# A small gate network moved from f32 to split fp32r products and one chunk later in a software-pipelined TensorE kernel

**Trace summary.** The page is one execution under the profiler, slowest core; times in us unless marked ns, Lnnn a source line. Parts: engine busy times, 40 slices in busy tenths (PEclk is TensorE's granted clock), DMA queues, the critical chain, the costliest instruction groups (busy, mean ns, idle before and its releaser), DMA issues.

```text
span 216.7 us, 5150 instructions
## 1 busy us (share of the span) xinstructions
PE 210.6 (97%) x1369; PEld 185.8 (86%) x1369; DVE 142.2 (66%) x481; ACT 123.7 (57%) x317; POOL 53.3 (25%) x85
## 2 busy tenths in 40 slices
PE   7889999999999999999999999999999999999995
PEld 3568988998899988998899988998899988998884
DVE  4554972888539853888639863688639864475474
ACT  2456745667546764667545764576546764536453
POOL 2046002350051403341060502432060602041000
PEclk9999999999999999999999999999999999999999
DMA  4999990603069701796049801795039511304101
GB/s 119 342 401 371 326 358 29 244 9 41 2 188 352 190 3 48 251 377 50 0 152 346 212 15 48 248 375 55 0 107 378 131 14 40 108 5 45 46 5 48
DMA packets 18368, 32.95 MB, mean 152 GB/s; under 512 B 2794, under 2 KB 4082, under 8 KB 18354
## 3 DMA queue, kind: packets, MB, share of 16 engines
q1 hardware_dynamic: 15856, 28.59, 37.2%
q0 software_dynamic: 1920, 3.94, 11.4%
q10 hardware_dynamic: 578, 0.26, 0.4%
HBM read 30.68 MB, written 2.10 MB: 151 GB/s over the span
## 4 chain that ended last, share of the span: by engine, by line
PE 93%; DMA 2%; SPq 2%; issue 1%; DVE 0%; ACT 0%; DVEq 0%
PE hb L948 14%; PE ab L998 13%; PE hb L984 7%; PE hb L985 7%; PE hb L983 7%; PE ab L1006 6%; PE ab L1005 6%; PE ab L1007 6%; PE kb L1067 3%; PE kb L1054 3%; PE fb L942 3%; PE fb L934 2%; DMA xt_in<-in_xt 2%; PE kb L1041 2%; PE kb L1060 1%; PE fb L923 1%
## 5 line engine op out<-in xcount | busy, mean ns | idle before, releaser
L694 DVE SCALAR_TENSOR_TENSOR h_lo<-hb,h_hi 128x512 fp32r<-128x512 f32 x64 | 43.1, 686 | 19.8 <-ACT h_hi L443 19.7
L443 ACT ACTIVATE h_hi<-hb 128x512 fp32r<-128x512 f32 x64 | 37.4, 595 | 24.0 <-PE hb L985 23.1
L998 PEld LDWEIGHTS ab<-h_sel,wo_in 128*128 128x128 f32 x256 | 32.8, 191 | 2.1
L998 PE MATMUL ab<-h_sel,wo_in 128*128 128x128 f32 x256 | 33.7, 275 | 0.0
L948 PE MATMUL hb<-x2t,wi_in 128*128 128x128 f32 x256 | 33.2, 280 | 0.0
L948 PEld LDWEIGHTS hb<-x2t,wi_in 128*128 128x128 f32 x256 | 30.9, 192 | 0.7
L373 POOL TENSOR_TENSOR x2l<-x2t,x2h 128x512 fp32r<-128x512 f32 x8 | 10.5, 1314 | 75.7 <-ACT x2h L436 75.7
L983 PE MATMUL hb<-x2h,swi_h 128*128 128x512 f32 x64 | 28.4, 444 | 0.0
L1005 PE MATMUL ab<-h_hi,swo_h 128*128 128x512 f32 x60 | 25.5, 424 | 0.0
L984 PE MATMUL hb<-x2l,swi_h 128*128 128x512 f32 x64 | 25.4, 396 | 0.0
L985 PE MATMUL hb<-x2h,swi_l 128*128 128x512 f32 x64 | 25.3, 396 | 0.0
(11 more groups left out here) (198 smaller groups left out, 371.2 us busy)
## 6 DMA issues: line engine op xcount, KB each, us to landing
wi_in<-in_wi SPq DMA_DIRECT2D x32, 256.0 KB, 3.8
wo_in<-in_wo SPq DMA_DIRECT2D x32, 256.0 KB, 5.1
x_in<-in_x SPq DMA_DIRECT2D x8, 256.0 KB, 6.0
kt<-in_sidet SPq DMA_DIRECT2D x8, 256.0 KB, 5.6
side_in<-in_side SPq DMA_DIRECT2D x8, 256.0 KB, 5.8
emb_in<-in_embed POOLq DMA_DIRECT2D x32, 64.0 KB, 3.4
xt_in<-in_xt SPq DMA_DIRECT2D x7, 256.0 KB, 5.9
wsub<-in_subj_wt POOLq DMA_DIRECT2D x28, 64.0 KB, 3.6
```

The costliest lines, as they stand in the source:

```text
L443: nc.scalar.activation(dst, flat(hb[c % NH]), ACT.Relu).then_inc(h_sb, 1)
L694: nc.vector.scalar_tensor_tensor(out=h_lo[c % NH][:], in0=flat(hb[c % NH]), scalar=0.0, in1=h_hi[c % NH][:].bitcast(F32), op0=ALU.max, op1 ...
L998: m = nc.tensor.matmul(acc[:, b, :], wo_in[g.p][:, b, k, :], h_sel[c % NH][:, b, :], start=k == 0 and b == 0, stop=k == FC - 1, skip_group ...
```

**Old kernel.**

| what | before |
|---|---|
| time, median of 3 runs | 220.1 us (220.04 to 222.46) |
| profiled execution: time, span | 218.76 us, 216.7 us |
| TensorE (PE) busy | 210.6 us, 97% of the span |
| weight loads (PEld) busy | 185.8 us, 86% |
| VectorE (DVE) busy | 142.2 us, 66% |
| ScalarE (ACT) busy | 123.7 us, 57% |
| chain that ended last, share of PE | 93% |
| granted TensorE clock | 1.0 in the whole run |
| one weight load of an expert, f32 (L948), mean | 192 ns |
| one weight load of a shared expert, fp32r (L985), mean | 188 ns |

**Computes.**

```python
def _dense(x, wi_, wo_):
    return jax.nn.relu(x @ wi_) @ wo_
s0 = _dense(x, swi[0], swo[0])          # two shared experts
s1 = _dense(x, swi[1], swo[1])
h = jax.nn.relu(jnp.einsum('bsd,bdf->bsf', x, wi[type_label]))
eo = jnp.einsum('bsf,bfd->bsd', h, wo[type_label])   # the selected expert
gate_in = jnp.concatenate([eo[:, 0], s0[:, 0], s1[:, 0]], axis=-1)   # token 0 only
w = jax.nn.softmax(jax.nn.relu(gate_in @ g1) @ g2, axis=-1)
return eo * w[:, 0] + s0 * w[:, 1] + s1 * w[:, 2]
```

**Patch.** All groups but the last get a gate in split fp32r. ScalarE rounds token 0 of the three expert outputs to a high part and VectorE takes the low part; g1 is split once, in the first step. `gate1` becomes nine fp32r passes of 4 columns instead of three f32 matmuls, `gate2` becomes two fp32r passes instead of one f32 matmul, and VectorE splits `gprod` between the two. On TensorE the two products move from c = 0 and 1 to c = 1 and 2, the scores of the attention from c = 6 to 7, and the transposes of its weights at c = 10 behind the pooled product. On ScalarE and VectorE the softmax steps of the gate and of the attention move along. On VectorE `gate2`, `low_xt`, `gate3` and the shares keep their order.

```diff
--- before.py
+++ after.py
@@ -101,6 +101,10 @@
         g1_sb = gate_sb[:, 0:EX * D].rearrange("p (e d) -> p e d", e=EX)
         g2_sb = gate_sb[:, EX * D:EX * D + EX]
 
+        g1_h = sb("g1_h", [128, EX, D], F32R)
+        g1_l = sb("g1_l", [128, EX, D], F32R)
+        ones_r = sb("ones_r", [128, 128], F32R)
+
         x_in = [sb(f"x_in{p}", [128, GS, D]) for p in range(2)]
         xt_in = [sb(f"xt_in{p}", [128, GS, S]) for p in range(2)]
         wsub = [sb(f"wsub{p}", [128, GS, D]) for p in range(2)]
@@ -134,7 +138,11 @@
         h_lo = [sb(f"h_lo{i}", [128, N], F32R) for i in range(NH)]
         eo = sb("eo", [128, EX, GS, S])
 
+        eo0_h = sb("eo0_h", [128, EX, GS], F32R)
+        eo0_l = sb("eo0_l", [128, EX, GS], F32R)
         gprod = sb("gprod", [128, GS, EX])
+        gprod_h = sb("gprod_h", [128, GS, EX], F32R)
+        gprod_l = sb("gprod_l", [128, GS, EX], F32R)
         gnmax = sb("gnmax", [128, GS])
         gsh = sb("gsh", [128, GS, EX])
         gexp = sb("gexp", [128, GS, EX])
@@ -187,6 +195,8 @@
         g1_ps, gprod_sb, g2_ps, gnmax_sb, gsh_sb, gexp_sb, gsum_sb, grec_sb, gw_sb, x3_sb = (
             sem(n) for n in ("g1_ps", "gprod_sb", "g2_ps", "gnmax_sb", "gsh_sb", "gexp_sb", "gsum_sb", "grec_sb",
                              "gw_sb", "x3_sb"))
+        gate_set, eo0h_sb, eo0l_sb, gprodh_sb, gprodl_sb = (
+            sem(n) for n in ("gate_set", "eo0h_sb", "eo0l_sb", "gprodh_sb", "gprodl_sb"))
         qt_sb, at_ps, nmax2_sb, p2_sb, rec2_sb, p2n_sb, p2t_ps, p2t_sb, pv_ps, out_rdy = (
             sem(n) for n in ("qt_sb", "at_ps", "nmax2_sb", "p2_sb", "rec2_sb", "p2n_sb", "p2t_ps", "p2t_sb",
                              "pv_ps", "out_rdy"))
@@ -447,6 +457,12 @@
                 if not g.first:
                     act.wait_ge(x3_sb, EX * GS * g.n)
                 nc.scalar.copy(eo[:, e].rearrange("p b s -> p (b s)"), flat(acc_of(g, e))).then_inc(eo_sb, 1)
+
+            def token0_high(g):
+
+                act.wait_ge(g1_ps, g.n)
+                act.wait_ge(eo_sb, EX * (g.n + 1))
+                nc.scalar.activation(eo0_h[:], eo[:, :, :, 0], ACT.Identity).then_inc(eo0h_sb, 1)
 
             def expert_out_early(g):
                 e, acc = EX - 1, acc_of(g, EX - 1)
@@ -513,6 +529,8 @@
                     if gf is not None:
                         if c == 0 and not gf.fresh:
                             high_xt(gf)
+                        if c == 2 and gb_ is not None:
+                            gate(gb_)
                         if c == 2 and not gf.fresh:
                             tanh(gf)
                         if c == 4:
@@ -520,15 +538,18 @@
                         if c == 9:
                             copy_pnt(gf)
                     if gb_ is not None:
-                        if c == 1:
+                        if c == 2 and gf is None:
                             gate(gb_)
-                        if c == 7:
+                        if c == 8:
                             exp2(gb_)
                         if c == 10:
                             copy_p2t(gb_)
                     if c == 3 and gm.first:
                         act.wait_ge(ld_swo, 16)
                         nc.scalar.activation(swo_h[:], swo_in[:], ACT.Identity).then_inc(sw_hi, 1)
+                    if c == 8 and gm.first:
+                        act.wait_ge(ld_gate, 16)
+                        nc.scalar.activation(g1_h[:], g1_sb, ACT.Identity).then_inc(gate_set, 1)
                     if c == 6:
                         expert_out(gm, 0)
                     if c == 11:
@@ -539,6 +560,7 @@
                     expert_out_early(gm)
                 else:
                     expert_out(gm, EX - 1)
+                    token0_high(gm)
 
             def back(g):
                 gate(g)
@@ -694,6 +716,23 @@
                 nc.vector.scalar_tensor_tensor(out=h_lo[c % NH][:], in0=flat(hb[c % NH]), scalar=0.0,
                                                in1=h_hi[c % NH][:].bitcast(F32), op0=ALU.max,
                                                op1=ALU.subtract).then_inc(hl_sb, 1)
+
+            def split_gate():
+                nc.vector.tensor_copy(ones_r[:], ones[:]).then_inc(gate_set, 1)
+                dve.wait_ge(gate_set, 2)
+                nc.vector.tensor_tensor(g1_l[:], g1_sb, g1_h[:].bitcast(F32), ALU.subtract).then_inc(gate_set, 1)
+
+            def token0_low(g):
+                dve.wait_ge(eo0h_sb, g.n + 1)
+                nc.vector.tensor_tensor(eo0_l[:], eo[:, :, :, 0], eo0_h[:].bitcast(F32),
+                                        ALU.subtract).then_inc(eo0l_sb, 1)
+
+            def split_gprod(g):
+                dve.wait_ge(gprod_sb, g.n + 1)
+                nc.vector.tensor_copy(gprod_h[:], gprod[:]).then_inc(gprodh_sb, 1)
+                dve.wait_ge(gprodh_sb, g.n + 1)
+                nc.vector.tensor_tensor(gprod_l[:], gprod[:], gprod_h[:].bitcast(F32),
+                                        ALU.subtract).then_inc(gprodl_sb, 1)
 
             def gate1(g):
                 dve.wait_ge(g1_ps, g.n + 1)
@@ -813,9 +852,12 @@
                         hidden_low(gm, c)
                     if c == 0:
                         if gb_ is not None:
-                            gate1(gb_)
+                            token0_low(gb_)
                         if gf is not None:
                             make_masks(gf)
+                        if gb_ is not None:
+                            gate1(gb_)
+                            split_gprod(gb_)
                     if c == 1:
                         if gb_ is not None:
                             gate2(gb_)
@@ -834,17 +876,19 @@
                             max1(gf)
                     if c == 4 and gf is not None:
                         norm1(gf)
-                    if c == 6 and gb_ is not None:
+                    if c == 7 and gb_ is not None:
                         max2(gb_)
                     if c == 7 and gf is not None:
                         subject_sum(gf)
-                    if c == 8 and gb_ is not None:
+                    if c == 9 and gb_ is not None:
                         norm2(gb_)
                     if c == 10 and gf is not None:
                         add_bias(gf)
                     if c == 7 and gm.first:
                         split_w1()
                         stacked_v()
+                    if c == 9 and gm.first:
+                        split_gate()
                 if gb_ is not None:
                     result(gb_)
 
@@ -1027,17 +1071,29 @@
                 elif k == FC - 1:
                     m.then_inc(early_ps, 1)
 
+            def gate1_split(g):
+                pe.wait_ge(out_rdy, GS * (g.n + 1))
+                pe.wait_ge(eo0l_sb, g.n + 1)
+                into = gate_bank(g)[:, 0, 0:GS]
+                for e in range(EX):
+                    nc.tensor.matmul(into, g1_h[:, e, :], eo0_h[:, e, :], start=e == 0, stop=False)
+                    nc.tensor.matmul(into, g1_h[:, e, :], eo0_l[:, e, :], start=False, stop=False)
+                    m = nc.tensor.matmul(into, g1_l[:, e, :], eo0_h[:, e, :], start=False, stop=e == EX - 1)
+                m.then_inc(g1_ps, 1)
+
+            def gate2_split(g):
+                pe.wait_ge(gprodl_sb, g.n + 1)
+                into = gate_bank(g)[:, 1, 0:GS * EX]
+                nc.tensor.matmul(into, ones_r[:], gprod_h[:].rearrange("p b e -> p (b e)"), start=True, stop=False)
+                nc.tensor.matmul(into, ones_r[:], gprod_l[:].rearrange("p b e -> p (b e)"),
+                                 start=False, stop=True).then_inc(g2_ps, 1)
+
             def gate1(g):
-                if last(g):
-                    pe.wait_ge(eo_sb, EX * g.n + EX - 1)
-                else:
-                    pe.wait_ge(out_rdy, GS * (g.n + 1))
+
+                pe.wait_ge(eo_sb, EX * g.n + EX - 1)
                 for e in range(EX):
-                    if last(g):
-                        if e == EX - 1:
-                            pe.wait_ge(token0_sb, 1)
-                    else:
-                        pe.wait_ge(eo_sb, EX * g.n + e + 1)
+                    if e == EX - 1:
+                        pe.wait_ge(token0_sb, 1)
                     m = nc.tensor.matmul(gate_bank(g)[:, 0, 0:GS], g1_sb[:, e, :], eo[:, e, :, 0],
                                          start=e == 0, stop=e == EX - 1)
                 m.then_inc(g1_ps, 1)
@@ -1099,11 +1155,11 @@
                     if c < CH:
                         hid(gm, c)
                     if gb_ is not None:
-                        if c == 0:
-                            gate1(gb_)
                         if c == 1:
-                            gate2(gb_)
-                        if c == 6:
+                            gate1_split(gb_)
+                        if c == 2:
+                            gate2_split(gb_)
+                        if c == 7:
                             scores2(gb_)
                         if c == 11:
```

(8 more changed lines are left out.)

**Forecast.** TensorE was taken to bound the kernel. Six steps growing 1.05 us each (6.3 us) plus 0.3 us for the step without front work gave 6.6 us, shaded a little to 226.0 us, range 221.8 to 228.5.

**Effect.** Run time went up by 4.5%.

The changed kernel takes 229.22 us (median of 4 runs, 227.87 to 230.71) against 220.07 us (4 runs): the ratio is 1.0449, 95% interval 1.0383 to 1.0514, so 9.15 us lie between the two medians. The ratio and its interval stand for a loss of 8.4 to 11.3 us. Some runs of a kernel fall in a slower state: ratios and intervals, and every time given with the experiments, are from the fast runs alone. The direction was forecast; the size was not: 226.0 us were expected and 228.5 us was the top of the range.

What follows compares the result with a forecast made beforehand.

Steps and rivals of the forecast that it cites:

- TensorE bounds the kernel: Whole run: TensorE has hardly an idle moment and carries the chain of waits, so lengthening its in-order program lengthens the run.
- The gate's passes cost 0.107 us each: Gate on TensorE: weight loads set the pace, so eleven passes instead of eight add about 0.32 us in each of seven steps.
- The product that needs the low part of xt: Front work on TensorE: gate2 comes 0.88 us nearer to this product on VectorE, so TensorE waits some 0.3 us.
- The scores product: Front work on TensorE: later shares delay the stacked tanh, so it begins near 94.3 instead of 93.22; step grows about 1.05 us.
- The transposes behind the pooled product: Attention on TensorE: moved there, they leave about 1.2 us for the copy of p2t, just enough.
- The step without front work: The one step of seven lacking front work: 0.3 us added.
- The sum was then shaded: Total of 6.6 us: shaded a little, since part of the shifts may be absorbed, giving 226.0 us.

**Why the prediction was right in its direction and too small.**

The main cause of the 9.15 us is waits that the later place makes, and not the passes that the split adds. A step grew by 1.29 us, from 24.69 to 25.98; 0.32 us of it are the three added passes and 0.97 us come from waits. With the place of gate and attention changed and the gate kept in f32, the same waits were there, a step took 25.65 us and the kernel 6.25 us more than before. With three of the four waits taken away by order alone, and all split passes kept, a step took 25.00 us and the kernel was 3.6 us slower than before, ratio 1.0161.

Two of the four waits come with the gate itself: its later results hold up VectorE, and with it the low part of xt and the stacked tanh, which TensorE needs for the front part. The other two come with the attention, which was shifted along: its transposes stand too close ahead of the product that needs their copy, and in the last step its normalised weights are late.

That does not make the split cheap. With the split gate at its old place none of the four waits was there, but TensorE waited 0.51 us a step for the low part of token 0, and the kernel was 6.35 us slower than before (ratio 1.0276). The later place removes that wait and creates others that are larger. So either half of the change costs some 6.3 us by itself, and both together 9.15.

- TensorE bounds the kernel and any length added to its program lengthens the run: right. Six steps grew by 1.29 us on average and the last by 1.33, 9.1 us in all.
- The gate's passes cost 0.107 us each whatever they stream, and an fp32r load costs as much as an f32 one, so three more passes cost 0.32 us a step: right. The passes start every 0.11 us, the gate's loads are recorded with 192 ns in f32 and in fp32r, and a step without the three added passes was 0.33 us shorter. The Trainium skill, on the page "TensorE: Matmul & The Clock Gate", section "LDWEIGHTS (loading the stationary operand)", gives a load time of the number of columns over 1.2 in nanoseconds; for 128 columns that makes an estimated 107 ns. The spacing of 0.11 us in the trace agrees with it; the recorded length of a load is longer.
- The product that needs the low part of xt waits some 0.3 us: right, 0.32 us.
- The scores product starts about 1.05 us late in the step, behind shares and stacked tanh: right in kind, slightly too large. It was 0.99 and 0.88 us late in turn, 0.93 on average. Moving the two VectorE operations ahead took both front waits away, and the step fell from 25.98 to 25.37 us.
- The transposes behind the pooled product leave about 1.2 us for the copy of p2t (the attention's transposed weights), just enough: this step failed, and it is the largest term that was missing. They left 1.14 us, and 1.43 were needed: TensorE started the transposes at 111.55 us and was free for the attention's last product at 112.69, but the copy ran until 112.84 and the product started at 112.98. That is 0.29 us in each of six steps, 1.7 us, and the step ended some 0.07 us later still, another 0.4 us. Moving that product behind one output product brought the step down by 0.37 us, from 25.37 to 25.00. The trace of the kernel before had the price: in its last step, which has no pooled product, the same sequence of transposes, one chunk and the product took 1.42 us, with TensorE free for the product at 201.88 + 0.23 = 202.11, 0.28 us before it started:

```profile
200.97 0.60 PE L1060 MATMUL kb<-ident,p2n 128*128 128x128 f32 x4
...
202.39 1.13 PE L1067 MATMUL kb<-p2t,side_in 128*128 128x128 f32 x8
```

- The step without front work costs only the passes, 0.3 us: this failed too. It lost 1.33 us. The normalised weights of the attention are made a chunk later on VectorE; in the other steps the pooled product stands in front of the transposes and covers that, and in the last step no such product exists, so TensorE waited 0.93 us. This is read from the trace; no run took this wait away with the rest of the change kept.
- The sum was then shaded from 6.6 to 5.9 us "since part of these shifts may be absorbed". The front waits did come out smaller, 5.6 us in six steps instead of 6.3, since the wait for the stacked tanh was 0.34 and 0.23 us in turn. The 1.7 and 0.4 us at the attention's last product and the 1.33 us of the last step make 9.1 us with them. That this meets the measured 9.15 us so closely is partly luck, as the interval of the ratio stands for 8.4 to 11.3 us.

**What to carry to other kernels.**

Here a pass of 4 or 12 columns took 0.11 us, as long as one of 128 columns, in f32 and in fp32r. At such a price, to replace an f32 matmul (two recorded passes) by three fp32r passes makes it longer, not shorter; from how many columns on the split pays is not shown by these runs. When a work item moves one slot later in a software pipeline, follow each of its consumers on the other in-order engines and subtract the slot from each margin: a margin that falls below zero is a wait on the bound engine, in the special last step as well. Such waits need not add up one by one: with the wait for the low part of xt (0.31 us) taken away alone, the step fell by 0.20 us, as the next wait took a third of it back. Ask also what the old place cost the new work: here the shift took away a wait of 0.51 us and made 0.97 us of others. And an engine's order can be worth more than its operations: here two swaps on VectorE and one on TensorE gave back 0.98 us of each step without removing any work.

**What the runs showed of the hardware that was not expected.**

A weight load's recorded 192 ns is not its price: loads and passes follow each other every 0.11 us when they stream 4 columns, in f32 and in fp32r alike, and eight f32 passes of 128 columns take 0.88 us.

In the profiled execution of the changed kernel TensorE's first products stayed slow some microseconds longer, at instructions that the change does not touch and with a granted clock of 1.0 in the records. Both executions take 1.06 us for four products at 8.29 us. From 10 us on the kernel before is faster, and the changed one is not: the next four products took 0.71 us in the one and 1.23 us in the other, and the first expert product started at 16.84 instead of 14.70 us:

```profile
10.13 0.71 PE L934 MATMUL hb<-wsub,head 128*128 128x128 f32 x4 [0.77 <-DMA wsub<-in_subj_wt]
```

```profile
10.05 1.23 PE L978 MATMUL hb<-wsub,head 128*128 128x128 f32 x4 [0.71 <-DMA wsub<-in_subj_wt]
```

The first step, which has no gate, took 21.91 us in this execution and 21.48 to 21.51 in the six others, so 2.5 us in all are lost here. In the profiles of the five experiments, four of which keep the split gate, the same four products took 0.71 us, so it is not bound to the change. The three other executions of the changed kernel had spans of 225.4, 226.2 and 227.5 us, where the 216.7 us of the kernel before and the 9.1 us read from the steps make 225.8. What causes it stays open; that steps were compared, and not spans, keeps it out of the readings above.
